# One bias product for the rotated channels of two heads, the constant channels added by ScalarE, and all loops unrolled

## The edit

The bias matrix `mb` becomes 64 rows deep and 64 columns wide for each head (the rotated channels only, without the row of ones). One product takes two heads: its 128 output channels are the 64 rotated ones of an even head and of the next odd one. There are 4 products for each quad, one for each bank. DVE still makes 8 adds of 512 columns for each quad, now over 64 partitions each. The other 64 partitions of `kq` (the channels that are not rotated) are written by ACT: 8 activations for each quad, each an identity with the constant bias of its head. They stand ahead of the square root for the norm of the quad before (`y_norm`) in ACT's program. The gram waits for both. POOL builds the smaller `mb` from a quarter of the elements. All hardware loops become straight code with constant addresses and wait values.

```diff
-        mb = hb_row
+        mb = sb("mb", [2 * ROT, 2 * H, 2 * ROT])
         def quads(eng, body):
-            body(0, True)
-            with eng.Fori(1, NQ) as g:
-                body(g, False)
+            for g in range(NQ):
+                body(g, g == 0)
         def skewed(eng, start, body):
             start()
-            body(0, True, False)
-            with eng.Fori(1, NQ - 1) as g:
-                body(g, False, False)
-            body(NQ - 1, False, True)
+            for g in range(NQ):
+                body(g, g == 0, g == NQ - 1)
...
-            gp.tensor_tensor(hb_row[...], hb_row[...], f1, ALU.mult).then_inc(s["mb_t"], 1)
-            gp.tensor_tensor(hbs_row[...], hbs_row[...], f2, ALU.mult).then_inc(s["mb_t"], 1)
+            gp.tensor_tensor(hb_r, hb_r, f1, ALU.mult).then_inc(s["mb_t"], 1)
+            gp.tensor_tensor(hbs_r, hbs_r, f2, ALU.mult).then_inc(s["mb_t"], 1)
             gp.wait_ge(s["mb_t"], 2)
-            gp.tensor_tensor(mb[...], hb_row[...], hbs_row[...], ALU.add).then_inc(s["mb_ready"], 1)
+            gp.tensor_tensor(mb[...], hb_r, hbs_r, ALU.add).then_inc(s["mb_ready"], 1)
...
             def decays(g, first):                      # ACT
+                act.wait_ge(s["rotT_ready"], QUAD * g + QUAD)
+                held(act, s["gram_psum"], QUAD * g, first)
+                for i in range(2 * H):
+                    act.activation(kq[2 * ROT:D, i, :, :], rotT[2 * ROT:D, i // H, QUAD * g:QUAD * g + QUAD, :], ACT.Identity,
+                                   bias=hb_col[2 * ROT:D, i // H, i % H:i % H + 1]).then_inc(s["kqp_ready"], 1)
                 if not first:
                     y_norm(g - 1)
...
                 for i in range(2 * H):                 # DVE
-                    m = 2 * H * g + i
-                    ve.wait_ge(s["bias_psum"], m + 1)
+                    ve.wait_ge(s["bias_psum"], H * g + i // 2 + 1)
...
-                    ve.tensor_tensor(kq[:, i, :, :], bank[(i + 2) % 4][:, :].rearrange("p (b s) -> p b s", b=QUAD),
-                                     rotT[:, i // H, bass.ds(QUAD * g, QUAD), :], ALU.add).then_inc(s["kq_ready"], 1)
+                    side = slice(2 * ROT * (i % 2), 2 * ROT * (i % 2) + 2 * ROT)
+                    ve.tensor_tensor(kq[0:2 * ROT, i, :, :], bank[(i // 2 + 2) % 4][side, :].rearrange("p (b s) -> p b s", b=QUAD),
+                                     rotT[0:2 * ROT, i // H, QUAD * g:QUAD * g + QUAD, :], ALU.add).then_inc(s["kq_ready"], 1)
...
-                for i in range(2 * H):                 # PE
-                    m = 2 * H * g + i
+                for i in range(H):
...
-                    held(pe, s["kq_ready"], m - 3, first and i < 4)
-                    pe.matmul(bank[(i + 2) % 4][:, :], mb[:, i, :], featT[:, bass.ds(QUAD * g, QUAD), :].rearrange("p b s -> p (b s)"),
+                    pe.matmul(bank[(i + 2) % 4][:, :], mb[:, 2 * i:2 * i + 2, :].rearrange("p i d -> p (i d)"),
+                              featT[0:2 * ROT, QUAD * g:QUAD * g + QUAD, :].rearrange("p b s -> p (b s)"),
                               start=True, stop=True).then_inc(s["bias_psum"], 1)
...
                         pe.wait_ge(s["kq_ready"], 2 * H * g + 2 * H)
+                        pe.wait_ge(s["kqp_ready"], 2 * H * g + 2 * H)
```

More of the change, by code:

```diff
@@ L189, in bass_decoder_block @@
             gvar_psum hT_psum h_psum h_scale h_small hc1_ready hc2_ready hc_ready hdq_ready hqT_psum
-            hqT_ready hro_ready hsl_ready kq_ready kv_psum lam_ready ln_mv ln_stats ln_std
+            hqT_ready hro_ready hsl_ready kq_ready kqp_ready kv_psum lam_ready ln_mv ln_stats ln_std
             mb_ready mb_t memset_done nmr_ready o_kept o_psum outer_ready part_ready pr_abs pr_ready
@@ L193, in bass_decoder_block @@
             rotT_ready rot_cos rot_ready rot_sin rr_ready rrs_ready rsd_ready rsq_ready shift_psum
[L194 to L198, removed]
+            sin_ready small sp_abs sp_exp sp_u stored tp_tanh val_ready vc_ready w0_loaded w1_loaded
+            w2_loaded w_abs w_sum w_tern wgt_ready wout_ready wv_ready wv_sum x1_ready x2_ready
+            x3_ready xb_ready xdT_psum xdT_ready xd_ready xn2T_kept xn2T_psum xn2_ready xnT_fetched
+            xnT_kept xnT_psum xnT_ready xn_ready xo_psum xo_ready xr_ready y_psum y_ready y_sq y_std
+            ygT_psum ygT_ready yg_ready yr_ready zv_ready
         """.split()
@@ L294, in _ @@
             gp.wait_ge(s["w1_loaded"], W1)
-            f1 = fm1[:, :].unsqueeze(1).broadcast_to([NF, 2 * H, D])
-            f2 = fm2[:, :].unsqueeze(1).broadcast_to([NF, 2 * H, D])
-            gp.tensor_tensor(hb_row[...], hb_row[...], f1, ALU.mult).then_inc(s["mb_t"], 1)
-            gp.tensor_tensor(hbs_row[...], hbs_row[...], f2, ALU.mult).then_inc(s["mb_t"], 1)
+            nr = 2 * ROT
+            hb_r, hbs_r = hb_row[0:nr, :, 0:nr], hbs_row[0:nr, :, 0:nr]
+            f1 = fm1[0:nr, 0:nr].unsqueeze(1).broadcast_to([nr, 2 * H, nr])
+            f2 = fm2[0:nr, 0:nr].unsqueeze(1).broadcast_to([nr, 2 * H, nr])
+            gp.tensor_tensor(hb_r, hb_r, f1, ALU.mult).then_inc(s["mb_t"], 1)
+            gp.tensor_tensor(hbs_r, hbs_r, f2, ALU.mult).then_inc(s["mb_t"], 1)
             gp.wait_ge(s["mb_t"], 2)
-            gp.tensor_tensor(mb[...], hb_row[...], hbs_row[...], ALU.add).then_inc(s["mb_ready"], 1)
+            gp.tensor_tensor(mb[...], hb_r, hbs_r, ALU.add).then_inc(s["mb_ready"], 1)
             def rotate(g, first):
```

## What the kernel has to compute

```python
z, v, B_raw, C_raw, dd_dt, dd_A, trap_logits, angle_logits = split(x @ W_in.T)
Bm = rmsnorm(B_raw, B_norm_w)[:, :, None, :] + B_bias[None, None]   # (b, s, head, 128)
Cm = rmsnorm(C_raw, C_norm_w)[:, :, None, :] + C_bias[None, None]
phase = cumsum(angle_logits, axis=1)
Bm, Cm = rotary(Bm, phase), rotary(Cm, phase)        # rotates channels 0..63, passes 64..127
# recurrence over s, per head:
state = alpha * state + beta * outer(v_prev, Bm_prev) + gamma * outer(v, Bm)
y = state @ Cm + D_param * v
y = rmsnorm(concat_heads(y)) * out_norm_w * silu(z)
x = x + y @ W_out.T
```

## Where the time went without the edit

| | |
|---|---|
| time, median of 3 runs | 340.12 us (339.56 to 340.19) |
| profiled execution, time | 340.61 us |
| profiled execution, span | 337.9 us |
| mean granted TensorE clock | 0.868 of full speed |
| PE busy | 251.1 us (74%) |
| DVE busy | 240.4 us (71%) |
| ACT busy | 173.2 us (51%) |
| POOL busy | 107.3 us (32%) |
| bias products L1146, 64 matmul instructions | 28.2 us busy |
| adds into `kq` L857, 32 | 21.3 us busy |

### One profiled run, no edit

The page is one execution under the profiler, slowest core; times in us unless marked ns, Lnnn a source line. Parts: engine busy times, 40 slices in busy tenths (PEclk is TensorE's granted clock), DMA queues, the critical chain, the costliest instruction groups (busy, mean ns, idle before and its releaser), DMA issues.

```text
span 337.9 us, 5088 instructions
## 1 busy us (share of the span) xinstructions
PE 251.1 (74%) x1222; PEld 159.8 (47%) x1230; DVE 240.4 (71%) x616; ACT 173.2 (51%) x411; POOL 107.3 (32%) x157
## 2 busy tenths in 40 slices
PE   0894469999899999994599896989641658566653
PEld 0541444346658677583365564665420315344352
DVE  5577998986966856666268878797529768684962
ACT  1586549834344344434422454446454676584863
POOL 0228036778810000000388978667000000000000
PEclk9999558999999999999579999999855767896975
DMA  7640100000000000000000000000000000101011
GB/s 198 152 142 0 31 2 1 0 2 2 0 0 2 1 0 0 0 0 0 16 8 25 17 9 17 9 0 1 2 0 0 1 0 0 32 2 31 0 31 31
DMA packets 10794, 6.45 MB, mean 19 GB/s; under 512 B 2172, under 2 KB 10134, under 8 KB 10776
## 3 DMA queue, kind: packets, MB, share of 16 engines
q1 hardware_dynamic: 10776, 6.24, 6.7%
HBM read 5.19 MB, written 1.05 MB: 18 GB/s over the span
## 4 chain that ended last, share of the span: by engine, by line
PE 55%; DVE 21%; issue 10%; ACT 9%; SPq 1%; DMA 1%; POOL 1%; DVEq 1%; ACTq 0%; POOLq 0%
PE bank L1146 8%; PE bank L1225 7%; PE bank L1292 5%; PE bank L1165 5%; PE bank L1175 4%; PE bank L1062 3%; PE bank L1301 3%; PE bank L1234 2%; PE bank L1101 2%; ACT dec L620 2%; DVE zv L921 2%; PE bank L1158 1%; PE bank L1245 1%; DVE bcn L801 1%; PE bank L1217 1%
## 5 line engine op out<-in xcount | busy, mean ns | idle before, releaser
L363 POOL TENSOR_TENSOR zv<-zv 128x512 f32<-128x512 f32 x32 | 38.8, 1235 | 1.3
L1225 PE MATMUL bank<-zv,upper 128*128 128x512 f32 x64 | 32.6, 629 | 2.4 <-POOL zv L363 2.0
L921 DVE TENSOR_TENSOR zv<-bank,zv 128x512 f32<-128x512 f32 x32 | 21.6, 686 | 13.8 <-PE bank L1225 12.8
L1146 PE MATMUL bank<-featT,hb_row 65*128 (+1 forms) x64 | 28.2, 594 | 0.0
L345 POOL TENSOR_TENSOR x<-x,o_b 128x512 f32<-128x512 f32 x4 | 6.0, 1493 | 69.1 <-ACT xn L521 69.1
L541 ACT ACTIVATE zv<-bank 128x128 f32<-128x128 f32 x16 | 4.4, 278 | 41.1 <-DVE zv L911 23.0
L1292 PE MATMUL bank<-zv,w 128*128 128x512 f32 (+1 forms) x32 | 22.8, 816 | 1.9 <-DVE rotT L993 1.1
L857 DVE TENSOR_TENSOR kq<-bank,rotT 128x512 f32<-128x512 f32 x32 | 21.3, 689 | 3.6 <-PE bank L1146 3.3
L499 ACT ACTIVATE junk<-zv 128x256 f32 (+1 forms) x16 | 6.7, 417 | 29.1 <-DVE zv L875 29.1
L927 DVE TENSOR_TENSOR zv<-zv 128x512 f32<-128x512 f32 x16 | 19.6, 1227 | 0.5
L1308 PE MATMUL bank<-identh,kq 128*128 128x128 f16 x64 | 6.8, 233 | 17.7 <-ACT dec L620 17.7
(11 more groups left out here) (225 smaller groups left out, 655.4 us busy)
## 6 DMA issues: line engine op xcount, KB each, us to landing
x<-in_x_dram SPq DMA_DIRECT2D x4, 256.0 KB, 3.6
hbs_row<-in_ctxT_dram SPq DMA_DIRECT2D x16, 64.0 KB, 1.9
out_dram<-xo SPq DMA_DIRECT2D x4, 256.0 KB, 2.2
w<-in_w_dram SPq DMA_DIRECT2D x2, 256.0 KB, 3.2
hb_row<-in_hb_row_dram SPq DMA_DIRECT2D x1, 260.0 KB
hbs_row<-in_hbs_row_dram SPq DMA_DIRECT2D x1, 260.0 KB
w_big<-in_w_big_dram SPq DMA_DIRECT2D x1, 256.0 KB, 3.0
w_q<-in_w_q_dram SPq DMA_DIRECT2D x1, 256.0 KB, 3.0
```

Of the source, the lines that this page charges most:

```text
L363: gp.tensor_tensor(outer[:, n % 2, half_, :].rearrange("p r (h e) -> p r h e", e=XE), keys[:, half_].unsqueeze(3).broadcast_to([128, XE // ...
L921: ve.tensor_tensor(prod[:, half_, :].rearrange("p r (h e) -> p r h e", e=XE), bank[4 + 2 * (n % 2) + i][:, :].rearrange("p (r h e) -> p r ...
L1146: pe.matmul(bank[(i + 2) % 4][:, :], mb[:, i, :], featT[:, bass.ds(QUAD * g, QUAD), :].rearrange("p b s -> p (b s)"), start=True, stop=Tru ...
L1225: pe.matmul(bank[4 + 2 * (n % 2) + i][:, :], upper[:, :], half_.rearrange("p r d -> p (r d)"), start=True, stop=True).then_inc(s["csum_psu ...
```

## A guess before measuring

The prediction took PE's bias products to bound a quad's start before, and DVE's eight adds to limit the gain; 2.6 us in the core and 0.8 for the loops took 340.1 to 336.7 us, range 334.8 to 339.7.

## On the chip

Change in run time: +2.1%.

| | before | changed |
|---|---|---|
| time, median | 340.13 us (339.56 to 340.19) | 347.48 us (345.22 to 347.87) |
| ratio to before, 95% interval | | 1.0206 (1.0161 to 1.0251) |
| profiled execution, span | 337.9 us | 345.6 us |
| mean granted TensorE clock | 0.868 | 0.816 |
| first bias product of the core | 70.9 us | 67.1 us |

The kernel became slower by about 2%. The last two rows of the table cut the span in three: the work ahead of the core ends 3.8 us sooner, the core takes 102.8 us instead of 91.2, and from there to the end it is 175.7 against 175.8 us. So everything that was lost was lost in the core, 11.6 us, and 3.8 us of it was paid for by an earlier start.

A forecast was written before the change was run, and what follows sets the result against it.

The forecast's parts named there:

- Eight adds bound the quad's start, not the products: Quad start: DVE keeps eight adds, 0.6 us each, so the gram starts 0.9 us sooner, about 1.1 in the first two quads.
- Passes of 0.60 us on ScalarE, which write the channels that aren't rotated: Quad start, ScalarE: eight passes of 512 columns at 0.60 us each take 4.8 us.
- The rival in which they take 0.78 us: ScalarE's passes take 0.78 us, mask over 1 us late in three quads, about 342 us; chance of slower 0.11.
- The decay mask comes no sooner, so little of it is kept: Third and fourth quad: the mask follows ScalarE's passes, comes no sooner; 0.35 us kept of each quad's 0.9.
- Core: 1.05 + 0.9 + 2 x 0.35 = 2.6 us: Core: the gains of the four quads, with 0.35 us each for the third and fourth, sum to 2.6 us.
- the way to the other side: Core: slow passes, late mask, and idle PE granted a lower clock in places, about 342 us; chance of slower 0.11.
- 0.8 us for the loops: All loops: straight code takes away their turns, most of them off the path; 0.8 us saved in all.

The follow-up runs named there:

- the three variants that share its code ahead of the core: The changed kernel with 11 useless products in TensorE's wait (331.72 us), with 5 (334.14 us), or with the square root ahead of ScalarE's passes (343.00 us).
- a variant with a wait of 3.30 us: The changed kernel with the square root of y's norm and its table load put ahead of ScalarE's eight passes again: 343.00 us, ratio 1.006 to the kernel before.

## Looking back

### Why the prediction was wrong

The main cause, outright: the change takes away 3.3 us of TensorE's work at the start of each quad, but the quad's first gram still has to wait for eight adds on VectorE, so a wait of 2.4 us opened there. In it TensorE's granted clock fell to half and stayed there for some 10 us, 9 of them nearly full of work, which made a quad 24.0 us long instead of 20.6. With nothing else changed than useless products put into that wait, the clock stayed up and the kernel took 331.7 us, 0.972 of the time before, where the change as it stands took 347.5 us, 1.021 of it.

- **Eight adds bound the quad's start, not the products: right, but its size came out by luck.** I had the first gram 0.9 to 1.1 us sooner. In the second quad it starts 6.9 us after the first bias product (89.58 to 96.52); before, 7.8 us (91.58 to 99.40). The third and fourth quad gain the same 0.9 us, the first only 0.7. I had put the adds 0.60 us apart, after one row of six; in all four quads they came 0.72 us apart, and eight took 5.72 us instead of 4.9. VectorE came free for them about as much sooner (in the third quad 1.05 us behind the first product, before 1.96), and the two errors cancelled. Why they are 0.72 us apart wasn't isolated. At 0.60 the wait would have been some 1.6 us, an estimate from these rows (ScalarE's last pass, which ended at 95.71, would then set the gram's start, and TensorE's work ended at 94.13). With five useless products put into the wait, one of 1.59 us was left in the first quad and the clock stayed up; whether it would have here, no run shows.
- **Passes of 0.60 us on ScalarE, which write the channels that aren't rotated: right.** Eight took 4.97 us, 0.62 each, and ended before the adds. The rival in which they take 0.78 us is not what happened.
- **The decay mask comes no sooner, so little of it is kept: right in size.** Where the clock was held up, a quad took 20.06 us against 20.58; I had kept 0.35 us for each of the last two, and 0.9 for the second, which also got only 0.5.
- **"Core: 1.05 + 0.9 + 2 x 0.35 = 2.6 us": here it failed.** The sum took every product of the core at its duration of before. For each quad it took 3.5 us of work from TensorE and made the quad's start about 0.9 us shorter, and never asked what TensorE does in the 2.4 us between. The core, its four quads and their end, then cost 11.6 us more instead of 2.6 less. As a saving for a clock that stays up the 2.6 us were about right: with the wait filled the core took 88.2 us, 3.0 less than before, of which straight code alone brings 0.7. The lower clock was named as part of the way to the other side, "in places", but tied to slow passes and a late mask; neither was needed. The trace of before showed a granted clock of 0.67 from 28 to 44 us, where TensorE was busy for 5.5 of 16 us, and 1.00 in the core, where it hardly waited (busy for 20.25 of 20.58 us in the third quad); that was the warning to be read. The Trainium skill, on the page "TensorE: Matmul & The Clock Gate", section "HAM oscillation — how this bites in real kernels", describes such a kernel, whose waits between bursts of products drop the clock each time, so that each burst begins at half clock. The trace agrees: in three of the four quads the clock was at 0.50 when the gram began, and in the first it fell while that gram ran (1.44 us). The waits that the page gives are longer than the 2.38 us that were enough here.
- **0.8 us for the loops: too small.** Straight code alone made the kernel 5.0 us faster (336.1 against 341.1 us on the same chip). One profiled execution places 2.0 us ahead of the core and 0.7 in it, and the time outside the span is 1.9 against 2.7 us; the rest isn't placed.
- **Left out: the smaller bias matrix.** In the changed kernel the core starts 1.8 us sooner still than with straight code alone, and 2.8 to 3.2 us in the three variants that share its code ahead of the core; no run changed the matrix alone. With the large matrix POOL works some 2.3 to 2.5 us at each of three passes while VectorE makes the angles, and some of VectorE's instructions take longer beside it: this one of 512 elements took 1.92 us with straight code alone, in the first fence below, and 0.43 in the changed kernel, in the second, where POOL has 64 x 512 elements at a time and is through before it starts. In the first fence it ends at 32.17, 0.3 us after POOL's pass.

```profile
30.25 1.92 DVE L734 TENSOR_SCALAR kq<-kq 128x512 f32<-128x512 f32 x1
...
29.55 2.34 POOL L297 TENSOR_TENSOR hb_row<-hb_row,hbs_row 65x1024 f32<-65x1024 f32 x1
```

```profile
27.16 1.37 POOL L297 TENSOR_TENSOR mb<-hb_row,hbs_row 64x512 f32<-64x512 f32 x1
...
29.01 0.43 DVE L739 TENSOR_SCALAR kq<-kq 128x512 f32<-128x512 f32 x1
```

### What to carry to other kernels

When work is taken from TensorE and its consumer isn't made faster by as much, the difference becomes a wait, and the wait can have a price beyond its length: ask whether the clock stays up through it, and what dense work stands behind it. Before giving up such a change, fill the wait with products into a bank that is started anew anyway: the trace then shows in one run whether the change was bad or only its wait. A change that bundles several edits should be priced by each: here straight code gave 5 us, the smaller products and the work moved to ScalarE half a microsecond for each quad as long as the clock held, and the wait that they opened cost some 16 us.

### What was not expected of the hardware

- A wait of 2.38 us on TensorE, after 6.90 us in which it was busy for 6.16, was enough to bring the clock from 1.00 to 0.50; at the same place neither one of 1.30 us in the quads two to four nor one of 1.59 us in the first was. In the quads two to four the clock went down about 1.4 us into the longer wait; in the first, with a wait of 2.67 us, only when the products had begun again, 0.8 us into the gram.
- It came back late: with TensorE busy for 8.62 of 9.00 us from 96.5 us on it was still 0.50 at 105.5 us, and in a variant with a wait of 3.30 us it was back 3.9 us after the products began again in one quad. So what such a wait costs is not given by its length alone.
- Eight VectorE adds in a row over 64 partitions began 0.72 us apart, six over 128 partitions in the third quad before 0.60 us apart, though one of either kind lasted 0.69 us.
- A VectorE instruction of 512 elements took 1.92 us in place of 0.43 while POOL made a tensor-tensor pass of 2.3 us. The Trainium skill, on the page "GPSIMD Engine Reference", section "Specifications", says that POOL's interface to SBUF is shared with VectorE and that the two contend in some forms of VectorE's instructions; the two rows above agree.
